# The sequential scan of the linear-attention memory, both groups of heads in one VectorE operation

### What is the reference?

```python
def t_step(M, kv):
    k_t, v_t = kv
    Mk = jnp.einsum('bhde,bhe->bhd', M, k_t)
    forget = Mk[..., :, None] * k_t[..., None, :]
    write = v_t[..., :, None] * k_t[..., None, :]
    return (M - alpha * forget + beta * write, None)
...
M, _ = jax.lax.scan(t_step, M, kv)
```

### Which lines change?

The loop over the heads goes away. Each operation spans both heads, 512 elements of the state for the three elementwise ones and 576 read elements for the row sum. The four operations of a step each wait for the one before on one semaphore. In the first step the two products on half the rows (ops 2 and 5) are merged over the heads in the same manner. So that head and half chunk join to one axis of constant stride, the rows of keys are laid out as (head, token, column) in place of (token, head, column), both where VectorE copies them and where ScalarE scales them. The joining of the halves after the scan keeps its form.

```diff
         def rows(name):
-            return m[name].rearrange("p (t h d) -> p h d t", t=C0, h=HPG)
+            return m[name].rearrange("p (h t d) -> p h d t", t=C0, h=HPG)
...
-        for beat in range(HPG * C1 + 1):
-            for n in range(2):
-                for h in range(HPG):
-                    t, second_half = divmod(beat - h, 2)
-                    if 0 <= t < C1:
-                        if second_half:
-                            scan_op(h, t, 3 + n)
-                        elif t:
-                            scan_op(h, t, n)
-                        elif n == 0:
-                            scan_op(h, t, 2)
+        shape, half_shape = (P, HPG * SUB, R0, DH0), (P, HPG * SUB, DH0, DH0)
+        M3 = m["mem"].rearrange("p (c d e) -> p c d e", c=HPG * SUB, d=R0)
+        u = m["mu"].rearrange("p (c d) -> p c d", c=HPG * SUB)
+        sums = m["mtmp"].rearrange("p h s d t -> p (h s) d t")
+
+        def keys_at(name, t):
+            return m[name].rearrange("p (c t d) -> p c t d", c=HPG * SUB, t=C1)[:, :, t]
+
+        for t in range(C1):
+            W3 = sums[:, :, :, t:t + DH0]
+            for op in (0, 1, 3, 4) if t else (2, 5, 3, 4):
+                if count[0]:
+                    e.wait_ge(ends[0], count[0])
...
+                elif op == 0:
+                    ins = e.tensor_tensor(W3, M3, keys_at("kac", t).unsqueeze(2).broadcast_to(shape), ALU.mult)
+                elif op == 1:
+                    ins = e.tensor_reduce(u, sums[:, :, :, t:t + DH0 + 1], AX.X, ALU.add)
+                elif op == 3 and t:
+                    ins = e.tensor_tensor(W3, u.unsqueeze(3).broadcast_to(shape), keys_at("kc", t).unsqueeze(2).broadcast_to(shape), ALU.mult)
+                elif op == 4:
+                    ins = e.tensor_tensor(M3, M3, W3, ALU.add)
...
+                ins.then_inc(ends[0], 1)
+                count[0] += 1
```

More of the change, by code:

```diff
@@ L425, in _ @@
         ends, count = (z["scan_even"], z["scan_odd"]), [0] * HPG
-        shape, half_shape = (P, SUB, R0, DH0), (P, SUB, DH0, DH0)
         def state(name, h):
             return m[name][:, h * SUB * MEM:(h + 1) * SUB * MEM]
[L431 to L457, removed]
@@ new lines, in _ @@
+        M3 = m["mem"].rearrange("p (c d e) -> p c d e", c=HPG * SUB, d=R0)
[8 more added lines that the diff above has]
+                    e.wait_ge(ends[0], count[0])
+                if op in (2, 5):
+                    first = sums[:, :, 0:DH0, t + DH0] if op == 2 else keys_at("kac", t)
+                    ins = e.tensor_tensor(W3[:, :, 0:DH0] if op == 2 else W3[:, :, DH0:R0], first.unsqueeze(3).broadcast_to(half_shape),
+                                          keys_at("kc", t).unsqueeze(2).broadcast_to(half_shape), ALU.mult)
+                elif op == 0:
[6 more added lines that the diff above has]
+                    ins = e.tensor_tensor(M3, M3, W3, ALU.add)
+                else:
+                    continue
+                ins.then_inc(ends[0], 1)
+                count[0] += 1
@@ L471, in _ @@
+        e.wait_ge(ends[0], count[0])
         for op in range(4):
             for h in range(HPG):
-                e.wait_ge(ends[h], count[h])
+                if count[h]:
+                    e.wait_ge(ends[h], count[h])
                 M = state("mem", h).rearrange("p (s d e) -> p s d e", s=SUB, d=R0)
@@ L520, in scaled_scan_rows @@
                 else:
-                    ins = e.activation(m[dst].rearrange("p (t h d) -> p h d t", t=C0, h=HPG)[:, h],
+                    ins = e.activation(m[dst].rearrange("p (h t d) -> p h d t", t=C0, h=HPG)[:, h],
                                        m["bank"][:, at + h, :].rearrange("p (d t) -> p d t", d=DH0), ACT.Copy, scale=m[rate][:, h:h + 1])
```

### What does the profiler show before the change?

One profiled execution on the slowest core, in us unless ns is written; L12 is line 12 of the kernel. 1 busy time (PEld: TensorE's weight loads), 2 busy tenths in 40 slices (PEclk: granted clock), 3 DMA queues, 4 the chain that ended last, 5 costly groups with the idle time before them and its releaser, 6 DMA issues.

```text
span 571.3 us, 12002 instructions; the slowest of 8 cores (560.0 to 571.3 us)
## 1 busy us (share of the span) xinstructions
PE 493.6 (86%) x4519; PEld 382.6 (67%) x4519; DVE 432.7 (76%) x827; ACT 331.6 (58%) x819; POOL 241.7 (42%) x164
## 2 busy tenths in 40 slices
PE   7994999958876488899999898899899999988892
PEld 7883899737644366667667576787665767765692
DVE  3699999998679299788888856458888888866332
ACT  2474799414343154687676657455577776865412
POOL 4065366418372744554543402047544345500201
PEclk8798899959689566899999999999799999999997
DMA  8751941023300000000000011001000000000001
GB/s 193 201 200 40 249 168 34 29 75 139 111 10 2 0 10 20 20 20 20 15 7 20 22 38 48 1 0 30 19 19 2 20 20 22 20 1 2 1 1 37
DMA packets 19819, 26.93 MB, mean 47 GB/s; under 512 B 3985, under 2 KB 14618, under 8 KB 19474
## 3 DMA queue, kind: packets, MB, share of 16 engines
q1 hardware_dynamic: 18514, 23.59, 15.6%
q0 software_dynamic: 1248, 2.57, 1.4%
HBM read 18.02 MB, written 4.63 MB: 40 GB/s over the span
## 4 chain that ended last, share of the span: by engine, by line
PE 39%; DVE 10%; ACT 8%; issue 5%; POOL 3%; ACTq 0%; DVEq 0%; POOLq 0%
PE bank L1425 6%; PE bank L1241 5%; ACT early L1624 4%; PE bank L866 4%; PE bank L1914 3%; PE bank L1411 2%; PE bank L1428 2%; PE bank L1924 2%; PE bank L1531 2%; DVE nmax L1773 2%; PE bank L1508 2%; PE bank L1489 2%; PE bank L1259 2%; PE bank L1463 2%; PE bank L858 2%
## 5 line engine op out<-in xcount | busy, mean ns | idle before, releaser
L1624 ACT ACTIVATE early<-bank,nmax 128x512 f32<-128x512 f32 (+3 forms) x128 | 66.1, 525 | 81.0 <-PE bank L1241 43.8
L891 POOL TENSOR_TENSOR work<-work,sint 128x512 f32<-128x512 f32 x28 | 37.2, 1347 | 90.2 <-ACT work L876 88.0
L1773 DVE TENSOR_REDUCE nmax<-bank 128x2 f32<-128x1024 f32 (+1 forms) x64 | 51.2, 821 | 25.0 <-PE bank L1428 24.5
L126 POOL TENSOR_TENSOR nrm<-nrm,minus_half 128x16 f32<-128x16 f32 x16 | 58.8, 3675 | 4.8 <-DVE nrm L900 3.5
L1724 POOL TENSOR_TENSOR early<-v,rsum 128x512 f32<-128x512 f32 x16 | 27.2, 1700 | 54.0 <-DVE rsum L1780 54.0
L1241 PE MATMUL bank<-early 128*64 128x512 f32 (+3 forms) x256 | 41.5, 445 | 0.1
L653 POOL DMA_INDIRECT y_rows<-xs x23 | 30.4, 1320 | 24.8 <-ACT xs L561 23.3
L1425 PE MATMUL bank<-qH,kH 64*128 64x512 f32 (+3 forms) x128 | 27.3, 424 | 10.5 <-ACT early L1624 8.2
L554 ACT ACTIVATE turned<-bank,bias_at 128x128 f32<-128x128 f32 x92 | 34.0, 711 | 1.0 <-PE bank L719 1.0
L1425 PEld LDWEIGHTS bank<-qH,kH 64*128 64x128 f32 x128 | 12.3, 189 | 25.8 <-ACT early L1624 16.9
L450 DVE TENSOR_REDUCE mu<-mtmp 128x32 f32<-128x288 f32 x62 | 27.5, 443 | 0.0
(11 more groups left out here) (310 smaller groups left out, 1549.5 us busy)
## 6 DMA issues: line engine op xcount, KB each, us to landing
w<-in_w SPq DMA_DIRECT2D x2, 2048.0 KB, 21.9
v2s<-v SPq DMA_DIRECT2D x30, 130.0 KB, 2.3
x_slots<-in_slots SPq DMA_DIRECT2D x1, 1495.0 KB, 14.3
xs<-x_slots SPq DMA_DIRECT2D x2, 520.0 KB, 7.0
early<-late SPq DMA_DIRECT2D x8, 128.0 KB
yg<-y_rows SPq DMA_DIRECT2D x4, 256.0 KB, 4.5
wqkv_raw<-in_wqkv SPq DMA_DIRECT2D x1, 768.0 KB, 5.1
turned<-in_wqkv SPq DMA_DIRECT2D x1, 768.0 KB, 4.3
```

The costliest lines, as they stand in the source:

```text
L126: return e.tensor_tensor(a, a, exponent, ALU.pow)
L891: return e.tensor_tensor(o[:, :, :, a:a + half], r[:, :, :, half - a:2 * half - a], m["sint"][:, l, :, t % NT, a:a + half].unsqueeze(2).br ...
L1624: ins = e.activation(m["p1"][:, h, KOFF[k]:KOFF[k] + KLEN[k]], m["bank"][:, FS + h, AT[k]:AT[k] + KLEN[k]], ACT.Exp, bias=m["nmax"][:, p % ...
L1773: ins = e.tensor_reduce(m["nmax"][:, p % 2, k, :], m["bank"][:, FS:FS + 2, AT[k]:AT[k] + KLEN[k]], AX.X, ALU.max, negate=True)
```

### What were the times without the change?

| | before |
|---|---|
| median of 3 runs | 573.72 us (571.36 to 576.95) |
| the profiled execution | 573.05 us |
| its span, slowest core | 571.3 us |
| spans of the 8 cores | 560.0 to 571.3 us |
| PE busy | 493.6 us (86%) |
| DVE (VectorE) busy | 432.7 us (76%), 827 instructions |
| ACT busy | 331.6 us (58%) |
| POOL busy | 241.7 us (42%) |

### Did it help?

New time over old: 1.0134, so slower.

The change makes the kernel slower. Over 20 runs each, the median went from 574.13 us to 580.1 us. The ratio of the changed kernel to the one before is 1.0134, with a 95% interval of 1.0102 to 1.0167, which is 5.9 to 9.6 us of 574.13 us, with 7.7 us in the middle. The ratio leaves out the runs in which one half of the chip was over 1% longer than the other at a lower clock, or which took over 1.5% more than the fastest, so it is not the quotient of the two medians.

The account below looks back on a forecast made before the run. The prediction took VectorE's scan to bound the kernel: 31 full steps at 0.20 us more gave +6.2 us, the shorter first step saved perhaps 0.3 us, in sum about +5.9 us. Forecast 579.6 us, range 576.5 to 582.5 us.

Parts of the forecast that it names:

- What bounds the stage: Where the change acts, VectorE's scan runs without idle time and bounds the kernel; TensorE waits 5.8 us for its result.
- the passing on: After the scan: what the scan gains or loses reaches the kernel's end one for one.
- What is given up: In a scan step: the overlap of some 0.08 us between neighbours of different heads; chained operations have gaps of about 0.035 us.
- What is gained: In each scan step: four of eight fixed costs per operation are removed.
- The sum: Whole kernel: +6.2 us over 31 full steps, less perhaps 0.3 us in the first, about +5.9 us.
- The step was put at 2.94 us: One full scan step: three products of 0.684 us, a row sum of 0.745 us and gaps; 0.20 us more than 2.73.
- The 0.3 us for the shorter first step: First, shorter scan step: perhaps 0.3 us saved.
- The other side: Rival in the scan: dependent gaps and tails hidden too, step 2.47 us, kernel 8 us faster; faster by over 1% got 0.04.
- The way to 565.5 us: Same rival: the chip hides a dependent operation's gap and tail as for interleaved ones, kernel 8 us faster, at 565.5 us.

Follow-up runs that it names:

- the kernel with two chains side by side: Changed kernel with merged heads and new layout, its 16 rows split into two chains of 8, same operation of both adjacent; 584.61 us, ratio 1.0176.

### Why was the prediction right?

The main cause of the measured outcome: with one chain of four operations a step, every VectorE operation needs the one right before it, so the end of each operation is exposed, which two interleaved chains hide. A step grew from 2.73 to 2.97 us, the scan from 86.7 to 93.8 us, and the kernel by 5.9 to 9.6 us, an interval that holds the scan's 7.1 us.

- **What bounds the stage.** The prediction took the scan for the bound, because TensorE waited 5.8 us for its result. On the slowest core it was: the wait grew to 11.0 us, and the time from the scan's result to the end stayed at 446 us (445.7 before). With a whole step of one head ahead of the step of the other, the scan grew by 23.5 us and the kernel by some 24 us (one run), which bears out the passing on over a range three times as large. But the prediction took the wait of one core for all. On cores 0 to 3 of the same execution TensorE came to the joined result 1.6 to 4.4 us after it was there, so of a loss of 7.1 us only some 2.7 to 5.5 us could reach TensorE there (an estimate from these figures). That the kernel lost about as much as the scan is measured; that it passes one for one holds where TensorE waits, and how the cores where it had not waited came to end as late is open.
- **What is given up.** The prediction said that independent neighbours overlap by some 0.08 us and that dependent ones have a gap of about 0.035 us. Both were borne out. With operations of an unchanged size but dependent neighbours, starts were 0.45 us apart for a product where they had been 0.34 us. An independent copy put behind each 512-element operation started 0.61 us after it and delayed nothing, though the next dependent one started only after 0.73 us.
- **What is gained.** Four operations less per step were to save four times the fixed part of a start. The saving is there, but small: two interleaved products of 256 elements need 2 x 0.34 = 0.68 us, and an independent operation could follow one product of 512 after 0.61 us, which saves 0.07 us. The dependent one follows after 0.73 us, which costs 0.12 us. Four such differences of 0.05 us make 0.2 us for a step, an estimate from these starts, and the step grew by 0.24 us.
- **The size.** The sum was +5.9 us and the scan measured +7.1 us. The step was put at 2.94 us from durations of 0.684 and 0.745 us, and the trace shows 0.693 and 0.753 us, so 3 x 0.009 + 0.008 = 0.035 us more, times 31 steps 1.1 us. That is the term that was too small: the duration of a 512-element product had been read from another line of the kernel, where it is 0.684 us after the change too. Another 0.2 us is rounding, as the step's working gives 0.207 us more and 0.20 was used. The 0.3 us for the shorter first step was a guess without a row; the scan's 7.1 us against 31 x 0.24 = 7.4 us leaves about as much for it. The 1.0134 of the kernel, 7.7 us of 574.13, agrees with the scan's 7.1 us within its interval. That the median of 580.1 us lies only 0.5 us from the forecast 579.6 us is in part luck, as the medians moved by 6.0 us and the ratio says 7.7 us.
- **The other side.** The way to 565.5 us, in which the chip hides the end of a dependent operation as well, is ruled out by the same starts: in the changed kernel every operation of a step needs the one ahead, and starts 0.03 to 0.04 us after that one has ended.

The Trainium skill bears on this in "VectorE: DVE Perf Modes", section "Rules for kernel authors", which says of chained VectorE operations that one should not try to fuse them for speed, as the pipe is emptied behind each of them regardless, and that one should keep down the number of operations and not that of semaphores. The loss here agrees with the first half. The runs disagree with the second as far as it would make the change a gain: the number per step fell from eight to four, and the scan lost 7.1 us. The section "The DRAIN you can't avoid" of the same page of the Trainium skill adds that a next operation that isn't held back starts earlier, and with that the trace of the kernel before agrees: independent operations start 0.08 us before the one ahead has ended. The Trainium skill's "Vector Engine (DVE) Microarchitecture Reference", section "Measured stream behaviour on trn2", states 1.0417 ns for a column and about 75 ns per instruction once queued ones overlap. By these figures 256 elements would need an estimated 0.34 us, and the trace agrees with starts 0.34 us apart for independent neighbours, but not for dependent ones, 0.45 us apart.

With the layout alone changed the kernel kept its time (ratio 1.000, 0.9955 to 1.0045), and with both heads merged, but the rows split into two independent chains half a step apart, it took 572.03 us (ratio 0.9958, 0.991 to 1.0007). So neither the strides nor the merging of heads as such is the cause.

### What carries over to other kernels?

In this kernel two independent chains of 256-element operations on VectorE beat one dependent chain of 512-element operations, by 0.24 us a step (other sizes and types were not run). Compare starts with starts, and count an operation at its full duration plus a small gap where its neighbour needs the result, and at the distance of starts where it doesn't. Sums of busy time mislead here, since they fell by 17 us while the stage grew by 7 us. When the order of such a chain is changed, look at GpSimd too, as what VectorE runs side by side can decide how long GpSimd's instructions take. And look at the wait for a stage's result on every core, not only on the slowest: here it stood at 3.2 to 7.2 us on four cores and at nothing on the other four.

### What did the runs show of the hardware that was not expected?

GpSimd's indirect DMA instructions can fall into step with VectorE's order. With the two row sums of a step side by side and six operations of two inputs in a row, they took one step of the scan each, once the first few had passed. The timeline of GpSimd in the kernel with two chains side by side:

```profile
41.90 2.42 POOL L643 DMA_INDIRECT x_slots<-xe,slot_of  x1 [0.30 <-issue]
44.63 2.43 POOL L643 DMA_INDIRECT x_slots<-xe,slot_of  x1 [0.30 <-issue]
```

Their starts are 44.63 - 41.90 = 2.73 us apart, exactly a step. In the kernel before, the same instructions started 1.37 us apart, half a step:

```profile
42.28 1.06 POOL L648 DMA_INDIRECT x_slots<-xe,slot_of  x1 [0.30 <-issue]
43.65 1.06 POOL L648 DMA_INDIRECT x_slots<-xe,slot_of  x1 [0.30 <-issue]
```

With the second chain half a step behind, the same VectorE operations in another order, their mean was 1.08 us again. That the order decides is shown; by what means is not. The row sums read one tensor and the other operations read two. That fits the Trainium skill's "GPSIMD Engine Reference", section "Specifications", which says that the engine's SBUF interfaces are shared with VectorE and contended by VectorE instructions with two SBUF inputs. That GpSimd gets its turn at the row sums is argued and not shown: in the kernel before, the row sums were 1.7 and 1.0 us apart by turns, and GpSimd's starts evenly 1.37 us, so they don't follow the sums one by one.
